# Another order of all four engines and other PSUM banks in a two-block sequence recommender

**Trace summary.** The page is one execution under the profiler, slowest core; times in us unless marked ns, Lnnn a source line. Parts: engine busy times, 40 slices in busy tenths (PEclk is TensorE's granted clock), DMA queues, the critical chain, the costliest instruction groups (busy, mean ns, idle before and its releaser), DMA issues.

```text
span 567.3 us, 15773 instructions
## 1 busy us (share of the span) xinstructions
PE 453.5 (80%) x6536; PEld 275.7 (49%) x6552; DVE 386.1 (68%) x986; ACT 325.3 (57%) x405; POOL 276.4 (49%) x262
## 2 busy tenths in 40 slices
PE   0013848799799789699999999799999999999683
PEld 0012447557556646565665466445654564434331
DVE  2635475789999899899789589488994666623100
ACT  0000612465755674575379658477796578787674
POOL 5777777787747787777778557710000000000000
PEclk9999965699998999989599999799999899999888
DMA  5757888866748747342259969973144146488698
GB/s 125 26 26 91 32 78 28 80 72 33 79 44 55 81 25 79 26 27 25 25 65 164 191 134 108 87 163 144 46 169 183 62 164 256 182 328 333 272 401 330
DMA packets 29110, 68.60 MB, mean 121 GB/s; under 512 B 8016, under 2 KB 11856, under 8 KB 29040
## 3 DMA queue, kind: packets, MB, share of 16 engines
q0 software_dynamic: 8192, 8.40, 36.0%
q1 hardware_dynamic: 20848, 59.19, 27.4%
HBM read 16.37 MB, written 51.20 MB: 119 GB/s over the span
## 4 chain that ended last, share of the span: by engine, by line
PE 39%; DMA 5%; DVE 5%; ACT 5%; issue 3%; ACTq 0%; DVEq 0%
PE dbl L1102 32%; PE dbl L1107 6%; DMA scores_out<-ost 5%; ACT ost L1004 3%; ACT FT L993 1%; DVE seq L538 0%; DVE zq L597 0%; DVE seq L535 0%; DVE offs L546 0%; DVE st L612 0%; DVE st L560 0%; DVE fin L736 0%; DVE fin L740 0%; DVE fin L738 0%; ACT KT L860 0%
## 5 line engine op out<-in xcount | busy, mean ns | idle before, releaser
L384 POOL DMA_INDIRECT emb<-item_emb,idx x256 | 274.8, 1074 | 95.0 <-issue 91.9
L1004 ACT ACTIVATE ost<-dbl 128x1000 f32<-128x1000 f32 x100 | 99.1, 1003 | 34.4 <-PE dbl L1102 27.1
L1102 PE MATMUL dbl<-items,FT 64*128 64x500 f32 x400 | 108.4, 638 | 10.1 <-ACT FT L993 4.5
L1107 PE MATMUL dbl<-ident,seq 128*128 128x128 f32 x256 | 38.0, 296 | 50.0 <-DVE seq L472 48.7
L1107 PEld LDWEIGHTS dbl<-ident,seq 128*128 128x128 f32 x256 | 30.8, 152 | 60.0 <-issue 37.4
L1102 PEld LDWEIGHTS dbl<-items,FT 64*128 64x128 f32 x400 | 34.3, 191 | 49.3 <-issue 40.6
L860 ACT ACTIVATE seqT<-dbl 128x1024 f32<-128x1024 f32 x16 | 16.4, 1024 | 52.8 <-PE dbl L1107 52.5
L1102 PEld LDWEIGHTS dbl<-halves,xT 128*128 128x128 f32 x256 | 35.5, 222 | 17.4 <-issue 17.2
L860 ACT ACTIVATE KT<-dbl,vec 128x1024 f32<-128x1024 f32 x32 | 35.4, 1109 | 11.9 <-PE dbl L1102 11.9
L466 DVE TENSOR_TENSOR seq<-emb,pos 128x1024 f32<-128x1024 f32 x16 | 19.5, 1221 | 32.8 <-DMA emb<-item_emb,idx 32.8
L1102 PE MATMUL dbl<-halves,xT 128*128 128x2 f32 x256 | 36.7, 274 | 3.3 <-DVE st L552 2.3
(11 more groups left out here) (168 smaller groups left out, 858.8 us busy)
## 6 DMA issues: line engine op xcount, KB each, us to landing
scores_out<-ost SPq DMA_DIRECT2D x100, 500.0 KB, 3.7
items<-items_t SPq DMA_DIRECT2D x25, 250.0 KB
emb<-item_emb,idx POOLq DMA_INDIRECT x256
zq<-tri_c SPq DMA_DIRECT2D x1, 384.0 KB, 3.3
wbd<-weights SPq DMA_DIRECT2D x2, 160.0 KB, 3.9
diag<-diag_c SPq DMA_DIRECT2D x1, 256.0 KB, 3.5
KT<-ids_tok SPq DMA_DIRECT2D x1, 128.0 KB, 2.1
KT<-ids_last SPq DMA_DIRECT2D x2, 64.0 KB, 2.5
```

Of the source, the lines that this page charges most:

```text
L384: pool.indirect_dma_start(out=emb[:, u, D * t:D * t + D], out_offset=None, in_=item_emb, in_offset=bass.IndirectOffsetOnAxis(ap=idx[:, col ...
L1004: act.activation(ost[:, q % OUTS, :, :], home["L", j][:, :].rearrange("p (h n) -> p h n", h=2)[:, :, 0:NB], ACT.Copy).then_inc(l_out, 1)
L1102: return pe.matmul(o, l, r, start=start, stop=True, skip_group_check=True)
L1107: last = pe.transpose(bank[:, P * j:P * j + P], src[:, P * j:P * j + P], ident[:, :])
```

**Starting point.**

| | before |
|---|---|
| time, median of 3 runs | 568.62 us (566.08 to 568.94) |
| time of the profiled execution | 569.12 us |
| its span | 567.3 us |
| mean granted TensorE clock | 0.93 |
| TensorE busy | 453.5 us (80%) |
| VectorE busy | 386.1 us (68%) |
| ScalarE busy | 325.3 us (57%) |
| GpSimd busy | 276.4 us (49%) |
| written to HBM | 51.20 MB |

**Task.**

```python
seq = (item_emb[input_ids] + pos_emb[None]) * mask
for i in range(2):
    q = _layernorm(seq, ln1_g[i], ln1_b[i])
    x = _mha(q, seq, Wq[i], bq[i], Wk[i], bk[i], Wv[i], bv[i]) + q   # one head, causal, key and query masks
    res = _layernorm(x, ln2_g[i], ln2_b[i])
    x = relu(res @ W1[i] + b1[i]) @ W2[i] + b2[i] + res
    seq = x * mask
return _layernorm(seq, lnf_g, lnf_b)[:, -1, :] @ out_item_emb.T      # 512 x 25000, fp32
```

**Patch.** Every engine but GpSimd does the same instructions in another order, and the stages take other banks of PSUM. On TensorE the transposes of x for both pairs (`front_xT`) stand together, with the query products behind them; the attention output of the second pair (`back_z(n, 1)`) ends body n and no longer stands in body n+1; three products in place of one or none follow the feature table in the same body. VectorE reads the second pair's embeddings (`pre_raw(n, 1)`) later, behind `last_attended`. ScalarE writes the feature table ahead of the last drains of its body. The table of turns is whole below, the bodies are cut to these parts.

```diff
@@ -269,18 +269,18 @@
             return side[:, SUMS + 2 * T * p:SUMS + 2 * T * p + 2 * T]
 
         TURNS = (
-            ("seqT", 0, 0, 2), ("PT", 1, 1, 1), ("L", 0, 4, 0), ("centre", 0, 2, 3),
-            ("z", 1, 1, 1), ("seqT", 1, 0, 0), ("L", 1, 4, 2), ("var", 0, 2, 3),
-            ("L", 2, 4, 1), ("f1", 0, 3, 3), ("L", 3, 4, 0), ("tok", 1, 2, 2),
-            ("tok", 0, 2, 1), ("V", 1, 0, 0), ("V", 0, 0, 2), ("K", 1, 0, 1),
-            ("f2", 0, 3, 3), ("xT", 0, 0, 0), ("L", 4, 4, 2), ("x2T", 0, 1, 1),
-            ("f3", 0, 3, 3), ("L", 5, 4, 0), ("Q", 0, 0, 2), ("L", 6, 4, 1),
-            ("K", 0, 0, 0), ("L", 7, 4, 2), ("f5", 0, 3, 3), ("xT", 1, 0, 1),
-            ("L", 8, 4, 0), ("f6", 0, 3, 3), ("S", 0, 0, 2), ("Q", 1, 0, 1),
-            ("L", 9, 4, 1), ("f7", 0, 3, 3), ("S", 1, 0, 0), ("L", 10, 4, 2),
-            ("x2T", 1, 1, 1), ("f8", 0, 3, 3), ("H", 0, 1, 2), ("sums", 0, 0, 3),
-            ("H", 1, 1, 1), ("L", 11, 4, 0), ("Y", 0, 1, 2), ("sums", 1, 0, 3),
-            ("PT", 0, 0, 0), ("Y", 1, 1, 1), ("L", 12, 4, 2), ("z", 0, 0, 0),
+            ("seqT", 0, 0, 1), ("var", 0, 2, 3), ("seqT", 1, 0, 0), ("L", 3, 4, 1),
+            ("K", 0, 0, 2), ("tok", 0, 2, 0), ("f1", 0, 3, 3), ("L", 4, 4, 1),
+            ("f2", 0, 3, 3), ("tok", 1, 2, 2), ("L", 5, 4, 0), ("f3", 0, 3, 3),
+            ("V", 1, 0, 1), ("K", 1, 0, 2), ("V", 0, 0, 0), ("L", 6, 4, 1),
+            ("L", 7, 4, 2), ("L", 8, 4, 0), ("xT", 0, 0, 1), ("xT", 1, 0, 2),
+            ("f5", 0, 3, 3), ("Q", 0, 0, 1), ("x2T", 0, 1, 2), ("f6", 0, 3, 3),
+            ("Q", 1, 0, 0), ("S", 0, 0, 1), ("f7", 0, 3, 3), ("L", 9, 4, 2),
+            ("H", 0, 1, 0), ("S", 1, 0, 2), ("f8", 0, 3, 3), ("L", 10, 4, 1),
+            ("x2T", 1, 1, 0), ("L", 11, 4, 1), ("H", 1, 1, 0), ("sums", 0, 0, 3),
+            ("L", 12, 4, 0), ("L", 0, 3, 2), ("Y", 0, 1, 1), ("Y", 1, 1, 0),
+            ("sums", 1, 0, 3), ("PT", 0, 0, 2), ("L", 1, 3, 1), ("L", 2, 3, 0),
+            ("z", 0, 0, 1), ("PT", 1, 0, 2), ("centre", 0, 1, 3), ("z", 1, 0, 2),
         )
         EVICTED = {
             "seqT": (s_seqT,), "K": (s_K,), "V": (s_V,), "xT": (s_xT,), "Q": (s_Q,), "S": (s_S,), "PT": (s_PT,),
@@ -764,88 +764,84 @@
...
-                if 0 <= n - 2 < STEPS:
-                    back_out(n - 2, 1)
-                if 0 <= n < STEPS:
-                    pre_bn(n, 0)
-                if 0 <= n - 2 < STEPS:
-                    last_columns(n - 2)
-                if 0 <= n - 1 < STEPS:
-                    back_square_sum(n - 1, 0)
-                if 0 <= n < STEPS:
-                    pre_raw(n, 1)
                 if 0 <= n - 3 < STEPS:
                     last_turned(n - 3)
                 if 0 <= n < STEPS:
-                    pre_seq(n, 1)
+                    pre_bn(n, 0)
+                if 0 <= n - 1 < STEPS:
+                    back_square_sum(n - 1, 0)
                 if 0 <= n - 2 < STEPS:
                     last_centre(n - 2)
-                if 0 <= n < STEPS:
-                    pre_bn(n, 1)
                 if 0 <= n - 3 < STEPS:
                     last_attended(n - 3)
                 if 0 <= n < STEPS:
+                    pre_raw(n, 1)
+                    pre_seq(n, 1)
+                    pre_bn(n, 1)
                     pre_var(n)
-                if 0 <= n - 1 < STEPS:
-                    back_square_sum(n - 1, 1)
-                if 0 <= n - 2 < STEPS:
-                    last_var(n - 2)
                 if 0 <= n - 3 < STEPS:
                     last_store(n - 3)
+                if 0 <= n - 2 < STEPS:
+                    last_var(n - 2)
...
-                if 0 <= n < STEPS:
-                    pre_norm(n, 0)
-                if 0 < n - 3 < STEPS and (n - 3) % 2:
-                    final_sums(n - 3)
-                if 0 <= n - 1 < STEPS:
...
-                if 0 <= n - 2 < STEPS:
+                if 0 <= n < STEPS:
+                    pre_norm(n, 0)
+                    pre_norm(n, 1)
+                    front_offs(n, 0)
+                if 0 <= n - 1 < STEPS:
...
@@ -1009,89 +1005,93 @@
...
+                if 1 <= n - 4 <= STEPS:
                     drain(n - 4, 10)
-                if 0 <= n < STEPS:
-                    front_exp(n, 0)
                 if 0 <= n - 1 < STEPS:
                     back_x2T(n - 1, 1)
+                if 0 < n - 3 < STEPS and (n - 3) % 2:
+                    final_features(n - 3)
+                if 1 <= n - 4 <= STEPS:
+                    drain(n - 4, 11)
+                if 0 <= n - 1 < STEPS:
+                    back_hidden(n - 1, 1)
                 if 0 <= n - 2 < STEPS:
                     last_exp(n - 2)
-                if 0 <= n - 1 < STEPS:
-                    back_hidden(n - 1, 0)
-                    back_hidden(n - 1, 1)
-                if 1 <= n - 4 <= STEPS:
-                    drain(n - 4, 11)
+                if 0 < n - 4 < STEPS and (n - 4) % 2:
+                    drain(n - 4, 12)
+                if 0 <= n - 2 < STEPS:
+                    last_keep(n - 2)
+                if 1 <= n - 3 <= STEPS:
+                    drain(n - 3, 0)
                 if 0 <= n < STEPS:
                     front_exp(n, 1)
                     front_turned(n, 0)
-                if 0 < n - 4 < STEPS and (n - 4) % 2:
-                    drain(n - 4, 12)
-                if 0 < n - 3 < STEPS and (n - 3) % 2:
-                    final_features(n - 3)
+                if 1 <= n - 3 <= STEPS:
+                    drain(n - 3, 1)
                 if 0 <= n < STEPS:
                     back_square(n, 0)
-                    back_z(n, 0)
                     front_turned(n, 1)
                 if 1 <= n - 3 <= STEPS:
-                    drain(n - 3, 0)
+                    drain(n - 3, 2)
+                if 0 <= n < STEPS:
+                    back_z(n, 0)
+                    back_z(n, 1)
...
@@ -1362,113 +1362,110 @@
...
-                if 0 <= n - 1 < STEPS:
-                    front_turn(n - 1, 1)
-                if 0 <= n - 3 < STEPS:
-                    last_turn(n - 3)
-                if 1 <= n - 4 <= STEPS:
-                    product(n - 4, 0)
-                if 0 <= n - 2 < STEPS:
-                    last_centre(n - 2)
-                if 0 <= n - 1 < STEPS:
-                    back_z(n - 1, 1)
-                if 0 <= n - 3 < STEPS:
-                    last_attend(n - 3)
...
+                    product(n - 4, 8)
+                if 0 <= n < STEPS:
+                    front_xT(n, 0)
+                    front_xT(n, 1)
                 if 0 <= n - 2 < STEPS:
                     last_weighted(n - 2)
                 if 0 < n - 3 < STEPS and (n - 3) % 2:
                     final_hidden(n - 3)
                 if 0 <= n < STEPS:
-                    front_xT(n, 1)
-                if 1 <= n - 4 <= STEPS:
-                    product(n - 4, 8)
+                    front_query(n, 0)
+                if 0 <= n - 1 < STEPS:
+                    back_x2T(n - 1, 0)
                 if 0 < n - 3 < STEPS and (n - 3) % 2:
                     final_out(n - 3)
                 if 0 <= n < STEPS:
+                    front_query(n, 1)
                     front_scores(n, 0)
-                    front_query(n, 1)
-                if 0 <= n - 2 < STEPS:
-                    last_keys(n - 2)
-                if 0 <= n < STEPS:
-                    front_masked(n, 0)
...
+                if 1 <= n - 4 <= STEPS:
+                    product(n - 4, 11)
+                if 0 <= n - 1 < STEPS:
+                    back_hidden(n - 1, 1)
                 if 0 <= n < STEPS:
                     front_sums(n, 0)
-                if 0 <= n - 1 < STEPS:
-                    back_hidden(n - 1, 1)
-                if 1 <= n - 4 <= STEPS:
-                    product(n - 4, 11)
+                if 0 < n - 4 < STEPS and (n - 4) % 2:
+                    product(n - 4, 12)
+                if 1 <= n - 3 <= STEPS:
+                    product(n - 3, 0)
                 if 0 <= n - 1 < STEPS:
                     back_out(n - 1, 0)
+                    back_out(n - 1, 1)
                 if 0 <= n < STEPS:
                     front_sums(n, 1)
                     front_turn(n, 0)
-                if 0 <= n - 1 < STEPS:
-                    back_out(n - 1, 1)
-                if 0 < n - 4 < STEPS and (n - 4) % 2:
-                    product(n - 4, 12)
+                if 1 <= n - 3 <= STEPS:
+                    product(n - 3, 1)
+                if 0 <= n - 2 < STEPS:
+                    last_turn(n - 2)
+                if 1 <= n - 3 <= STEPS:
+                    product(n - 3, 2)
                 if 0 <= n < STEPS:
                     back_z(n, 0)
+                    front_turn(n, 1)
+                if 0 <= n - 1 < STEPS:
+                    last_centre(n - 1)
+                if 0 <= n - 2 < STEPS:
+                    last_attend(n - 2)
+                if 0 <= n < STEPS:
+                    back_z(n, 1)
```

(185 more changed lines are left out.)

34 lines of the change are left out of this document (12 added, 22 removed).

**Forecast.** VectorE bounds the kernel up to about 275 us, TensorE is fuller from 300 us, stores bound the last stretch. Half of TensorE's 14 us of lost clock and idle time returns: 568.6 - 7 = 561.5 us, range 549 to 574.

**Outcome.** Change in run time: +1.4%.

The changed kernel is slower: 577.58 us median (571.86 to 581.57, 4 runs) against 568.78 us for the kernel before in the same comparison, a ratio of 1.0136 with a 95% interval of 1.0083 to 1.0189. On another chip, with more rounds, the ratio was 1.0175 (1.0115 to 1.0235). The chips differ by more than that (the kernel before takes 568.8, 571.4, 574.6 and 585.5 us in four comparisons), so times are compared only with the kernel before of the same comparison. The ratios and their intervals leave out slow runs, those over 1.5% above the fastest of the same kernel, while the medians are those of all runs. The profiled execution took 571.86 us, the fastest of its four, and so shows less of the loss than the median does.

What follows compares the result with a forecast made beforehand.

Steps and rivals of the forecast that it cites:

- half of 14 us of lost clock and idle time would come back: TensorE's low clock and idle time; about half back, 7 us, from the third feature table onwards, carried to the end.
- 10 us of low clock in three windows: TensorE at 250 to 275, 275 to 300 and 350 to 375 us: 3.0 + 3.75 + 3.5 us of full-speed work lost, estimated.
- 4.05 us of idle time: TensorE's idle time at 350 to 375 us, counted besides the 10 us of low clock.
- 13.82 us in the chain: ScalarE behind one store at 366.98 us, while gathers fill the DMA engines (share 0.93); the gathers remain.
- VectorE's stretch has little to give: Up to about 275 us VectorE sets the pace; a new order can win only its idle 2 us per 50 us.
- the last 81 us stay: From the third feature table, 486.47 us, to the end: 42.1 us to the last table, then 25 chunks stored; unchanged.
- The way to the slower side that the prediction named: VectorE finishes the last block's attended rows before the second pair's tokens: 1.5 us in eight steps, 580 us; slower 0.22.

**Why the prediction was wrong.**

The forecast was 561.5 us, 7 us faster; the median was 577.58 us, a ratio of 1.0136.

**What decided it: the stores of the middle.** Two of four batches are stored while TensorE still works on the tokens. On one chip the old order took 574.58 us and the new one 583.53, 9 us apart; with 20 of 1000 columns stored of the first 50 chunks they took 565.66 and 566.61 us, 1 us apart. So the stores cost the old order 8.9 us and the new one 16.9 us, and this difference of 8 us, known to several us, is about the loss. With the gathers and item loads cut as well, the orders tied again (545.48 and 544.97 us). What the traces show in that stretch is TensorE standing in the middle of a group of matmuls until a 16 KB packet of its instruction queue has landed. Its waits without a releaser between 250 and 420 us sum to 12.3 us in the changed kernel, 6.4 us in the kernel before, 4.2 and 4.4 us with these stores cut. Behind the stops it runs at a lower granted clock (0.76 over 17 us behind one of 3.62 us, 1.00 ahead of it). In one trace ScalarE also waited 4.85 us for an output buffer that was still being stored, and held TensorE up for 4.7 us. How the 8 us divide between stops, low clock and buffers was not isolated: cutting the stores lessens all three at once. Nor do the traces add up to the loss: the new order's profiled executions (571.86 and 578.29 us) lie over 5 us below their medians (577.58 and 583.53), and the second one of the old order (577.6 us) lies above all other runs on its chip. So that the early stores make the difference is shown by the times, and by which of these ways is argued.

**The step that failed: half of 14 us of lost clock and idle time would come back.** The prediction counted 10 us of low clock in three windows and 4.05 us of idle time, and took them for gaps of the old order that another order closes. They were for the most part not the order's: with gathers, item loads and early stores cut, the old order ran at a clock of 0.99 and the new one at 1.00 over 250 to 420 us, and took 545.48 and 544.97 us. The 4.05 us, at 355 us, ended 1.4 us behind an instruction packet. No wait of the schedule stood in that gap. The new order had more such gaps, and the mean clock in the middle stayed at 0.94. The prediction also read 13.82 us in the chain as ScalarE standing behind one store. It was no such wait: in that trace ScalarE's longest wait for a store is 1.9 us.

**That VectorE's stretch has little to give: right in these traces.** The second pair's normalised tokens of step 4 (counted from 0) were ready at 250.4 us in the changed kernel and at 251.8 us in the kernel before.

**That the last 81 us stay: it became 84.4 us, mostly by work moved there.** From the third feature table to the end it took 84.4 us against 80.8, of which 46.4 against 42.1 us to the last table. The new order leaves 24 more matmuls (3.2 us) behind the third table, and the same 46.4 and 42.1 us appear with gathers, item loads and early stores cut, where the two orders tie in total. So most of the 4.3 us is work moved across the table, which the prediction did not count; the rest stays open. Putting chunks 4 and 11 on other banks made that part longer (50.5 us), so the repeated bank is not its cause.

**The way to the slower side that the prediction named, VectorE held up by the last block's attended rows at 1.5 us in each step, 580 us: near the measured 577.58 us by luck.** That wait is 1.2 us in all between 250 and 420 us. One step further along the same rows, where VectorE copies them after TensorE has transposed them, it stood 8.0 us in two waits, and did not wait in the kernel before (VectorE's waits: total us, times, longest us):

```profile
DVE OT L697 <- PE dbl L1282: 8.0, 2, 4.2
```

Both waits follow a stop of TensorE in the second pair's attention output (the copies start at 294.1 and 359.0 us), and with gathers, item loads and early stores cut one wait of 1.3 us is left. For VectorE's normalised tokens TensorE waited 0.4 us in this stretch of that trace, and 3.2 us in the changed kernel's trace of 578.29 us. So VectorE was held up mainly by the stops, and little of it came back to TensorE.

**What stays open:** why the new order meets more of these stops. They came back at the same places in the unmodified kernel's traces (second pair's scores of step 5, 3.62, 3.62 and 0.88 us; second pair's attention output of the same step, 3.17, 4.00 and 3.80 us), groups of many short matmuls. Moving one long product in between shrank the stops in the attention output to 1.83 and 0.93 us, the scores then stopped for 6.36 us, and the time stayed (577.93 us). That the density of short matmuls sets the stops is therefore argued and not shown.

**What to carry to other kernels.**

A gap of TensorE inside a group of equal matmuls, with "issue" as its releaser, is looked up in the instruction queue's packets before anyone reorders work: if a packet lands just ahead of its end, as behind all eight such gaps over 0.3 us here, the engine was most likely out of instructions, and a model of engines and waits alone will not see it. Here these gaps shrank when DMA traffic was cut. Two schedules can be compared with the traffic cut in both: a tie there and a difference with the traffic says that the schedules differ in what the traffic costs them. And a low granted clock in a window is counted as a loss of the schedule only after it is known what made the gap ahead of it.

**What the runs showed of the hardware that was not expected.**

Waiting for instructions can take very long: one stop of 16.46 us at 131 us, in a trace without any instruction packet from 118.5 to 145.4 us while gathers held 73.9% of the DMA engines. On that chip the changed kernel took 596.23 us and the kernel before 585.45.

Away from such events two executions of one order repeat each other to 0.2 us. ScalarE's instructions of the changed kernel end 24.55 to 24.75 us later than the same instructions of its version with little traffic, all 175 of them that end between 358 and 529 us. The lag had been 7.8 us at 284 us and grew mainly in three jumps, of 3.9, 6.1 and 4.8 us, which follow TensorE's stops at 285.9, 317.3 and 348.8 us (2.48, 3.62 and 3.17 us). So two traces of one order can be laid over each other, and the jumps of the difference point to single events.

The Trainium skill, page "DMA: Bandwidth & Descriptors", says that each DMA engine takes turns between its queues, a whole packet at a time. No run here shows which queue an instruction packet waited behind.
